# A vision tower on one core: alternating output rows for two halves in the rotary attention, and a wider step between the pieces of the last wave

## The edit

In the rotary part, half 0 keeps its output rows (heads 0 and 1 of a group of four in rows 0 to 33, heads 2 and 3 in rows 64 to 97) and half 1 has them exchanged. The loop of the length sums has the halves inside and the images outside. The projection takes its blocks of weights for half 1 in the exchanged order. The step between pieces in the last wave, `REST_SKEW`, goes from 3 to 5.

```diff
+        def quad_rows(half, two):
+
+            at = 64 * (two ^ half)
+            return slice(at, at + HH)
...
         def pe_rot_lengths(pe, p, two):
-            at = bank(p, 0)[64 * two:64 * two + HH, N:N + 64].rearrange("p (k u r i) -> p k u r i", k=HALVES, u=2, r=2)
-            for half in range(HALVES):
-                for i in range(IMG):
+            for i in range(IMG):
+                for half in range(HALVES):
+                    at = bank(p, 0)[quad_rows(half, two), N:N + 64].rearrange("p (k u r i) -> p k u r i", k=HALVES, u=2, r=2)
                     last = nc.tensor.matmul(at[:, half, i // 8, :, i % 8],
                                             squares(p)[:, half, i, :, :].rearrange("p r t -> p (r t)"), pair_ones,
                                             start=True, stop=True)
...
         def pe_rot_scores(pe, p, half):
             for i in range(IMG):
                 for two in range(2):
-                    o = bank(p, i // 8)[64 * two:64 * two + HH, 0:N].rearrange("p (k i t) -> p k i t", k=HALVES, t=T)
+                    o = bank(p, i // 8)[quad_rows(half, two), 0:N].rearrange("p (k i t) -> p k i t", k=HALVES, t=T)
                     last = nc.tensor.matmul(o[:, :, i % 8, :],
...
-                    last = nc.tensor.matmul(bank(p, 0)[rows(half), 0:N], roto[:, QUADS * g + r, :], QQ[:, half, p, :, r, :],
+                    last = nc.tensor.matmul(bank(p, 0)[rows(half), 0:N], roto[:, QUADS * g + (r ^ 2 * half), :], QQ[:, half, p, :, r, :],
                                             start=r == 0, stop=r == QUADS - 1)
...
-        REST_SKEW = 3
+        REST_SKEW = 5
```

## What the kernel has to compute

```python
q = _rmsnorm(_rope(q), q_norm_w)
k = _rmsnorm(_rope(k), k_norm_w)
...
scores = jnp.einsum('bqgtd,bqgsd->bqgts', q, k) * scale
scores = jnp.where(mask[None, None, None], scores, NEG)
attn = jax.nn.softmax(scores, axis=-1)
out = jnp.einsum('bqgts,bqgsd->bqgtd', attn, v)
...
return out @ wo.T
...
h = h + _L1_attn_ref(_layernorm(h, axis=-1), ...)
```

## Baseline

| what | value |
|---|---|
| median of 3 runs | 710.38 us (705.08 to 711.84) |
| time of the profiled execution | 712.46 us |
| span of the profiled execution | 709.5 us |
| mean granted TensorE clock | 0.904 |
| TensorE matmul busy (PE) | 634.0 us (89%) |
| TensorE weight load busy (PEld) | 460.7 us (65%) |
| VectorE busy (DVE) | 333.4 us (47%) |
| ScalarE busy (ACT) | 397.8 us (56%) |
| GpSimd busy (POOL) | 174.1 us (25%) |
| chain that ended last, share of PE | 73% |

### One profiled run, no edit

The page is one execution under the profiler, slowest core; times in us unless marked ns, Lnnn a source line. Parts: engine busy times, 40 slices in busy tenths (PEclk is TensorE's granted clock), DMA queues, the critical chain, the costliest instruction groups (busy, mean ns, idle before and its releaser), DMA issues.

```text
span 709.5 us, 21373 instructions
## 1 busy us (share of the span) xinstructions
PE 634.0 (89%) x9270; PEld 460.7 (65%) x9270; DVE 333.4 (47%) x711; ACT 397.8 (56%) x892; POOL 174.1 (25%) x238
## 2 busy tenths in 40 slices
PE   4999779889989979976889999979899999896897
PEld 4665457657757747744777776758767888664453
DVE  6558435236235335333477456585543466454100
ACT  3689546586586676574477676332433234342564
POOL 6000422122121121225411101365433255310000
PEclk9999879999999999996899999776779788878799
DMA  8997430000000000000000010000000000000000
GB/s 339 433 424 325 151 158 2 2 28 0 0 11 17 0 0 3 2 1 0 2 3 3 4 31 3 1 2 3 2 3 3 2 3 3 3 2 1 1 17 16
DMA packets 7184, 35.56 MB, mean 50 GB/s; under 512 B 3138, under 2 KB 3522, under 8 KB 4802
## 3 DMA queue, kind: packets, MB, share of 16 engines
q1 hardware_dynamic: 7106, 34.42, 12.2%
HBM read 33.86 MB, written 0.56 MB: 49 GB/s over the span
## 4 chain that ended last, share of the span: by engine, by line
PE 73%; DVE 10%; ACT 10%; issue 3%; POOL 2%; DMA 1%; DVEq 0%; SPq 0%; ACTq 0%; POOLq 0%
PE banks L737 6%; PE banks L416 6%; PE banks L498 6%; PE banks L491 6%; PE banks L262 4%; PE banks L402 4%; PE banks L328 4%; PE banks L295 3%; PE banks L543 3%; PE banks L533 3%; PE banks L266 3%; PE banks L507 3%; PE banks L1002 2%; PE banks L989 2%; PE banks L518 2%
## 5 line engine op out<-in xcount | busy, mean ns | idle before, releaser
L376 POOL TENSOR_TENSOR ES<-ES,stats 98x272 f32<-98x272 f32 x48 | 31.8, 663 | 152.6 <-DVE stats L372 152.6
L1472 POOL TENSOR_TENSOR arena<-arena,NR 128x544 f32<-128x544 f32 x32 | 40.2, 1257 | 74.5 <-DVE NR L1292 74.5
L498 PE MATMUL banks<-consts,ES 128*34 128x2 f32 x1024 | 47.7, 184 | 8.6 <-DVE arena L1292 8.5
L498 PEld LDWEIGHTS banks<-consts,ES 128*34 128x34 f32 x1024 | 46.5, 137 | 12.9 <-issue 12.5
L1077 ACT ACTIVATE arena<-arena 128x3072 f32<-128x3072 f32 x16 | 43.9, 2763 | 15.6 <-DMA arena<-in_img 10.9
L491 PE MATMUL banks<-Z,arena 64*128 64x272 f32 x256 | 50.6, 513 | 2.0 <-DVE NR L1292 1.8
L402 PEld LDWEIGHTS banks<-PH,VT 32*64 32x64 f32 x1536 | 40.4, 131 | 14.9 <-issue 12.6
L737 PE MATMUL banks<-arena,VT 128*64 128x256 f32 x384 | 46.6, 395 | 2.3 <-DVE VT L1221 2.3
L402 PE MATMUL banks<-PH,VT 32*64 32x68 f32 x1536 | 47.1, 224 | 0.0
L282 DVE TENSOR_TENSOR NR<-banks,NR 128x272 f32<-128x272 f32 x36 | 15.9, 442 | 66.0 <-ACT NR L278 65.7
L410 ACT COPY arena<-banks 128x272 f32<-128x272 f32 x96 | 32.7, 387 | 24.3 <-PE banks L402 24.2
(11 more groups left out here) (192 smaller groups left out, 1321.5 us busy)
## 6 DMA issues: line engine op xcount, KB each, us to landing
arena<-in_img SPq DMA_DIRECT2D x16, 1536.0 KB, 12.1
arena<-in_ff_r SPq DMA_DIRECT2D x1, 2064.0 KB, 11.9
LW<-in_layers SPq DMA_DIRECT2D x4, 483.5 KB, 3.3
arena<-in_rot_w SPq DMA_DIRECT2D x1, 1216.0 KB, 7.3
PH<-in_w_patch SPq DMA_DIRECT2D x1, 768.0 KB, 3.9
arena<-in_win_w SPq DMA_DIRECT2D x1, 704.0 KB, 3.8
out<-arena SPq DMA_DIRECT2D x8, 68.0 KB
arena<-in_top_w SPq DMA_DIRECT2D x1, 512.0 KB, 3.7
```

Of the source, the lines that this page charges most:

```text
L498: last = nc.tensor.matmul(at[:, half, i // 8, :, i % 8], squares(p)[:, half, i, :, :].rearrange("p r t -> p (r t)"), pair_ones, start=True ...
L1472: nc.gpsimd.tensor_tensor(q, q, NR[:, p].rearrange("p k (i t) -> p k i t", t=T), ALU.add).then_inc(r_done[p], 1)
```

## On the chip

The edit cost 1.5% of the run time.

The changed kernel took 719.81 us (median of 4 runs, 717.47 to 721.04) against 711.11 us for the kernel before: a ratio of 1.0147 with a 95% interval of 1.0074 to 1.022. It is slower, by about 1.5%. Runs that lay over 1.5% above the fastest run of their kernel are left out of the ratios, and of the medians that follow. The span of the profiled execution is 715.6 us at a mean granted clock of 0.902.

A forecast was written before the change was run, and what follows sets the result against it. TensorE was taken to bound the last wave between 460 and 640 us. 710 - 20 (length sums) + 8 (longer start and end) - 5 (better mixing) = 693 us; predicted 692 us, range 676 to 706.

The forecast's parts named there:

- The length sums: L498 in the last wave: alternating output row groups saves about 26 us of TensorE time, of which 20 us are kept.
- The rival: Length sums bound by weight loads or low clock, nothing saved: 718 us; chance 0.04 for slower by over 1%.
- The longer wave: Last wave of 85 ticks instead of 79: costs 8 us, less some 5 us won back by better mixing.
- The first term: Longer start and end of the last wave: some 5 us at the end and 3 at the start.
- the gain of the second: Between 460 and 640 us, pieces further apart mix stages better and win back some 5 of 12 idle us.
- The prediction's own way to the other side: Length sums save nothing and the longer wave costs 8 us: 718 us; chance 0.04 for slower by over 1%.

## Review

### Why the prediction was wrong

The kernel is slower because the wider step between the pieces costs 32.1 us, while the alternating rows save 22.1. With the rows alone the kernel took 687.72 us against 709.84; with the step alone 740.42; with both 719.81.

**The length sums: right in the main.** These are the matmuls that add up the squared queries. The prediction said that they are slow because neighbours write the same group of output rows and cannot overlap, and that alternating would save about 26 us of TensorE, of which 20 reach the end. They went from 47.7 to 22.3 us, and with the rows alone the kernel was 22.1 us faster. Two points of that reading need correcting. Neighbours overlapped before too, only less: a record of 184 ns came every 46.6 ns. And part of the 26 us was the clock. The prediction set two calls of the length sums, 2.29 and 3.83 us, beside one of the scores at 1.23; the first ran at the upper clock level, the second almost wholly at the lower (granted clock 1.00 and 0.52). Two more calls of the length sums from the timelines, at the lower level (0.50 in both), the kernel before first (L498) and then the changed one (L503):

```profile
455.73 4.00 PE L498 MATMUL banks<-consts,ES 128*34 128x2 f32 x64
```

```profile
480.85 2.08 PE L503 MATMUL banks<-consts,ES 128*34 128x2 f32 x64
```

So alternating about halved a call at either level, from 2.29 to 1.23 us and from 4.00 to 2.08. At the upper level that is 17 us for the 16 calls; the 25 us measured hold calls at the lower level as well, and fewer of these in the changed kernel.

The rival, that the weight loads or the clock bind them and nothing is saved, is out: the weights are the same, and their loads came down as well (46.5 us busy before, 21.2 after). The Trainium skill's page "TensorE: Matmul & The Clock Gate", section "The mechanism", has weight loads overlap running matmuls only when the row group, that is the input rows, differs. The trace does not agree: every matmul here uses all 128 input rows, and in one call of the changed kernel, 568.33 to 569.56 us, weight loads were busy for 1.21 of the 1.23 us in which matmuls were; in one of before, 569.08 to 571.37 us, for 2.27 of 2.29. The Trainium skill's page "TensorEngine Tiling (Array Packing)", section "Key Properties", lets different tiles load and multiply in parallel, and with that the fall from 47.7 to 22.3 us agrees.

**The longer wave: the step that failed.** The prediction priced it at 8 us for a longer start and end (85 ticks instead of 79), less 5 us for a better mix of stages: 3 us in all. It was 32.1 us. The first term was too small by a factor of three, and the gain of the second did not come. The two kernels with the alternating rows show it, three windows each (start, middle and last 60 us of the last wave, which runs from its first centring matmul to the first matmul of the experts; the number behind x is that of records). Three steps apart:

```profile
core 0: us, PE busy (x) PEld busy (x) DVE busy (x) ACT busy (x) POOL busy (x), PEclk, DMA share, GB/s
317.40:453.40 136.00, 121.04 (x2018) 93.01 (x2018) 76.70 (x219) 87.09 (x249) 36.17 (x66) 0.90 0.02 6
453.40:576.30 122.90, 108.37 (x2672) 83.39 (x2670) 82.12 (x127) 50.77 (x99) 62.88 (x53) 0.88 0.01 3
576.30:636.30 60.00, 48.50 (x826) 35.21 (x822) 29.48 (x85) 22.51 (x45) 11.53 (x10) 0.78 0.01 2
```

Five steps apart, the changed kernel:

```profile
core 0: us, PE busy (x) PEld busy (x) DVE busy (x) ACT busy (x) POOL busy (x), PEclk, DMA share, GB/s
317.50:453.50 136.00, 119.52 (x1792) 89.59 (x1792) 65.93 (x191) 78.13 (x218) 33.23 (x63) 0.84 0.02 6
453.50:605.80 152.30, 135.25 (x3094) 104.56 (x3092) 94.55 (x172) 66.26 (x141) 68.76 (x59) 0.88 0.01 3
605.80:665.80 60.00, 42.79 (x620) 31.30 (x620) 25.64 (x69) 16.72 (x34) 8.15 (x7) 0.70 0.01 2
```

- *Start and end.* In the first 136 us the changed kernel gets 226 matmul records fewer done, in the last 60 us 206 fewer, at a granted clock of 0.84 against 0.90 and 0.70 against 0.78. Weighed with the busy time per record that each kind of matmul has in the kernel with three steps, that is 13 and 12 us of work. It moves to the middle, where three steps do 115 us of work in 122.9 us; at that rate it costs some 26 us, against the 8 forecast.
- *The middle* does 139 us of work in 152.3 us, 0.92 us per us instead of 0.94: some 4 us more. TensorE's idle share there is 11% instead of 12%, and the clock 0.88 in both. Pieces further apart did not mix better. The two add up to the 29.4 us by which the wave grew between these two kernels (318.9 to 348.3 us); the split is an estimate.
- *Busy and idle.* Of the 29.4 us, TensorE's busy time has 19.7 and its idle time 9.8, for the same matmuls; the wider step with the old rows added 19.1 and 10.1 us. So the forecast had the idle time wrong too: it was to shrink by some 5 us. The mean clock of the wave fell from 0.87 to 0.83, which puts 118 us at the lower level instead of 83. What that does to one block is plain in the timeline: 32 records of the mixing (the values weighted by the softmax, L538) take 0.99 us at the upper level and 1.69 at the lower, and all of them 27.0 us with three steps and 36.2 with five. An estimate from these two block times: 35 us more at the lower level make some 14 us of the 19.7.

One wait shows how the distance sets what stands between a matmul and what it needs. At the end of each piece TensorE computes gate scores (L966), VectorE picks two experts in a chain of small operations, and TensorE turns the mask (L973). The timeline of TensorE with three steps and the alternating rows:

```profile
598.60 1.07 PE L966 MATMUL banks<-arena,Z 128*128 128x16 f32 x8 [1.48 <-DVE Z L282]
599.59 3.74 PE L548 MATMUL banks<-arena 128*64 128x272 f32 x16
603.26 0.89 PE L523 MATMUL banks<-consts,arena 98*128 98x98 f32 x8
603.99 0.84 PE L523 MATMUL banks<-consts,ES 98*128 98x98 f32 x8
604.67 0.60 PE L973 MATMUL banks<-consts,arena 128*128 128x128 f32 x4
```

The projection (L548) and the transposes (L523) of the next pieces fill the 5 us of the choice. The timelines of TensorE, then of VectorE, in the changed kernel:

```profile
623.80 1.06 PE L966 MATMUL banks<-arena,Z 128*128 128x16 f32 x8 [0.17 <-DVE Z L282]
624.79 0.99 PE L538 MATMUL banks<-PH,VT 32*64 32x68 f32 x32
630.95 1.12 PE L973 MATMUL banks<-consts,arena 128*128 128x128 f32 x4 [5.16 <-DVE arena L1326]
```

```profile
623.67 0.72 DVE L590 TENSOR_TENSOR arena<-banks,consts 98x544 f32<-98x544 f32 x1
...
626.57 0.35 DVE L602 RECIPROCAL stats<-stats 98x32 f32<-98x32 f32 x1
626.84 0.16 DVE L1313 TENSOR_TENSOR arena<-banks,arena 128x64 f32<-128x64 f32 x1
...
630.67 0.23 DVE L1326 TENSOR_TENSOR arena<-arena 128x64 f32<-128x64 f32 x1
```

Now a single block of mixing (L538) lies between, and VectorE first does another piece's softmax (L590 to L602) before the choice (L1313 to L1326). TensorE stands 5.16 us. Over the end of the wave these waits rose from 4.8 us with three steps to 12.4 with five:

```profile
PE banks L973 <- DVE arena L1326: 12.4, 4, 5.2
```

**What follows for the price of a distance.** A tick is one round of the program order, in which every piece under way does one step. With the alternating rows and distances of three and five, uniform or mixed, the wave cost 3.91 to 4.10 us per tick on average; with the old rows it cost 4.35 at three and 4.39 at five. So on average a tick with one or two pieces was not much cheaper than one with four, which is the opposite of what pricing six extra ticks at 8 us assumed: with five steps throughout they cost 29.4 us. With the alternating rows and even distances a tick was dearer still: 4.33 us at four steps (723.59 us in all) and 4.37 at two (699.64). At even distances neighbouring pieces do the same kind of step of the rotary heads in one tick, and TensorE's largest wait was for just that, 12.2 us for VectorE's turns at four and 14.9 us for GpSimd's additions at two. That this is the whole reason is argued, not shown.

**What stays open.** Widening the distance only from the rotary keys on cost 27 us and only up to them 16 us, but both 32. That either of them alone already thins out the start of the wave is one reason; whether it is all is not shown. Nor was it shown what makes the clock fall, or how much of the step's cost it makes by itself and how much follows from the waits.

**The sum.** 710 - 20 + 8 - 5 = 693 should have read 710 - 22 + 32 = 720. The prediction's own way to the other side, 718 us because the rows save nothing and the wave costs 8, comes near the time for the wrong reason.

### What to carry to other kernels

When small matmuls have few output rows, let neighbours write different halves of the output partitions: with the same instructions this about halved their time on TensorE, and most of it reached the end of a kernel that TensorE bounds. In a software pipeline with in-order engines, do not price the extra ticks of a wider distance by the work that is missing in them; look up what a tick costs in the trace, and look at which stages of two pieces fall into one tick. Time two changes that come in one diff apart before judging either.

### What the runs showed of the hardware

Matmuls that read all 128 input rows overlap more with their neighbours when their output rows differ: at the upper clock level 64 records took 1.23 us when they alternated and 2.29 us in one group of output rows, at the lower level 2.08 and 4.00 us. Over both levels 1024 records with a mean of 178 ns took 22.3 us in all, 21.8 ns each, against 46.6 ns each (47.7 us).

TensorE's granted clock moved between its two levels many times in every kernel's wave, and its time at the lower level is not ordered by TensorE's idle time: 117 us (0.83 over 343.6 us) with 35.2 us idle in the kernel before, 83 us with 41.0 us idle with the rows alone, 142 us with 44.7 us idle at four steps. The Trainium skill's page "TensorE: Matmul & The Clock Gate", section "A second HAM failure mode: psum-queue depth-cycling", tells of a kernel in which short idle times between groups of matmuls make the clock swing between its levels. The swinging here agrees with it; these three pairs show that idle time alone does not tell how long the lower level lasts here.
